# Block 1's second product in 512 columns, and a weight split spread over two steps

**Profiler page.** How to read it: one execution, slowest core, us unless ns; L and a number is a source line. 1 busy time by engine, 2 the same in 40 slices (tenths; PEclk the granted TensorE clock), 3 DMA queues, 4 the chain that set the end, 5 groups by cost and what they waited for, 6 DMA issues and landing times.

```text
span 207.4 us, 3447 instructions
## 1 busy us (share of the span) xinstructions
PE 202.8 (98%) x1127; PEld 174.5 (84%) x1127; DVE 162.5 (78%) x342; ACT 147.3 (71%) x258; POOL 140.7 (68%) x124
## 2 busy tenths in 40 slices
PE   7999999999999999999999999999999999999993
PEld 3778898998888888888888888888888888888993
DVE  7798998675998979697988868697877868485555
ACT  3369897969687795959798695967779596837300
POOL 2545697589596795949496794939597693905950
PEclk9999999999999999999999999999999999999999
DMA  6998840000000000000000000000020202014025
GB/s 202 327 408 284 267 175 0 5 0 0 0 3 2 0 0 2 0 0 0 0 3 0 0 2 0 3 0 2 0 101 0 101 0 101 0 41 161 3 101 202
DMA packets 5344, 12.94 MB, mean 62 GB/s; under 512 B 722, under 2 KB 1106, under 8 KB 5332
## 3 DMA queue, kind: packets, MB, share of 16 engines
q1 hardware_dynamic: 5186, 12.72, 17.0%
q10 hardware_dynamic: 146, 0.07, 0.1%
HBM read 8.60 MB, written 4.19 MB: 62 GB/s over the span
## 4 chain that ended last, share of the span: by engine, by line
PE 92%; DVE 4%; POOL 1%; issue 1%; POOLq 1%; DVEq 0%
PE ps_h L840 42%; PE ps_o L870 11%; PE ps_h L870 10%; PE ps_o L858 7%; PE ps_n L821 7%; PE ps_h L875 6%; PE ps_o L875 6%; PE ps_h L807 2%; PE ps_o L801 1%; POOL gated L290 1%; PE ps_h L795 1%; DVE X L788 1%; DVE gated L782 1%; POOLq L54 1%; DVE X L628 1%
## 5 line engine op out<-in xcount | busy, mean ns | idle before, releaser
L597 DVE TENSOR_TENSOR g_lo<-ps_h,g_hi 128x512 fp32r<-128x512 f32 x64 | 43.6, 685 | 27.5 <-ACT g_hi L480 27.4
L309 POOL TENSOR_TENSOR norm<-norm,rows 128x1024 f32<-128x1024 f32 x13 | 31.3, 2405 | 33.1 <-DVE norm L585 33.1
L477 ACT ACTIVATE ps_h<-ps_h,cond 128x512 f32<-128x512 f32 x64 | 42.3, 661 | 15.2 <-PE ps_h L840 12.5
L840 PE MATMUL ps_h<-n_hi,w_hi 128*128 128x512 f32 x128 | 50.2, 392 | 0.0
L840 PE MATMUL ps_h<-n_hi,w_lo 128*128 128x512 f32 x128 | 50.1, 391 | 0.0
L480 ACT ACTIVATE g_hi<-ps_h 128x512 fp32r<-128x512 f32 x64 | 38.3, 599 | 2.0
L840 PE MATMUL ps_h<-n_lo,w_hi 128*128 128x512 f32 x128 | 39.7, 391 | 0.0
L297 POOL TENSOR_TENSOR gated<-gated,gates 128x1024 f32<-128x1024 f32 x12 | 28.9, 2410 | 6.9 <-DVE gated L613 6.9
L303 POOL TENSOR_TENSOR gated<-gated,gateb 128x1024 f32<-128x1024 f32 x12 | 28.8, 2403 | 0.5 <-issue 0.3
L840 PEld LDWEIGHTS ps_h<-n_lo,w_hi 128*128 128x128 f32 x128 | 24.0, 188 | 5.4 <-DVE n_lo L592 0.3
L840 PEld LDWEIGHTS ps_h<-n_hi,w_hi 128*128 128x128 f32 x128 | 24.1, 188 | 4.8 <-issue 0.3
(11 more groups left out here) (87 smaller groups left out, 311.9 us busy)
## 6 DMA issues: line engine op xcount, KB each, us to landing
X<-x SPq DMA_DIRECT2D x7, 512.0 KB, 5.9
y<-X SPq DMA_DIRECT2D x7, 512.0 KB, 2.6
w<-ssm_bwd_w SPq DMA_DIRECT2D x4, 256.0 KB, 6.8
w<-ff_w SPq DMA_DIRECT2D x4, 256.0 KB, 5.6
adaw<-ada_w SPq DMA_DIRECT2D x3, 256.0 KB, 4.4
adaw<-ffada_w SPq DMA_DIRECT2D x3, 256.0 KB, 6.1
X<-x SPq DMA_DIRECT2D x2, 256.0 KB, 3.1
b2s<-b SPq DMA_DIRECT2D x1, 384.0 KB, 7.6
```

What stands on the lines that cost most here:

```text
L309: nc.gpsimd.tensor_tensor(nt, nt, shift[f].unsqueeze(1).broadcast_to([P, NT, D]), ALU.add).then_inc(s_norm, 1)
L477: nc.scalar.activation(ps_h[:, c, :], ps_h[:, c, :], func, bias=b1s[:, f * HC + c:f * HC + c + 1]).then_inc(s_gelu, 1)
L597: nc.vector.tensor_tensor(g_lo[q][:, c, :], ps_h[:, c, :], g_hi[q][:, c, :].bitcast(F32), ALU.subtract).then_inc(s_glo, 1)
L840: last = nc.tensor.matmul(ps_h[:, c, :], w1_block(w, k, c), n[:, k, :], start=(m == 0), stop=(m == len(terms) - 1))
```

**Old kernel.**

| what | value |
|---|---|
| median time | 209.58 us |
| the profiled execution: its time / its span | 209.19 us / 207.4 us |
| TensorE (PE) busy | 202.8 us, 98% |
| VectorE (DVE) busy | 162.5 us, 78% |
| ScalarE (ACT) busy | 147.3 us, 71% |
| GpSimd (POOL) busy | 140.7 us, 68% |
| chain that ended last | PE 92%, DVE 4%, POOL 1% |
| second product, 256 columns, high part (L858) | 120 matmuls, mean 285 ns |
| wide second product, 512 columns (L870, into ps_o) | 96 matmuls, mean 403 ns |
| GpSimd multiplication by the gate (L297) | 12, mean 2410 ns |
| GpSimd addition of the gated bias (L303) | 12, mean 2403 ns |

**Reference program.**

```python
norm = layernorm(x) * (1 + scale) + shift;  norm = where(m, norm, 0)
fwd  = gelu(norm @ ssm_w1 + ssm_b1) @ ssm_w2 + ssm_b2      # exact gelu
bwd  = gelu(norm @ bwd_w1 + bwd_b1) @ bwd_w2 + bwd_b2      # the two flips cancel
x    = x + gate_msa * where(m, fwd + bwd, 0)
ff   = gelu_tanh((layernorm(x) * (1 + scale_mlp) + shift_mlp) @ ff_w1 + ff_b1) @ ff_w2 + ff_b2
out  = x + gate_mlp * ff
```

**Patch.**

`WIDE0` becomes 1: block 1's second product, made in step 2, is now wide too, its low half is copied by ScalarE (`low_part(1, j)`, behind the weight copies) and joined by VectorE (`join`, behind `scale_rows(4)`), and GpSimd multiplies block 1 by the gate and adds the bias in step 3 in whole blocks. Step 2's first product doesn't wait for a join (`behind_plain`). GpSimd's remainders of `w1[1]` stay in step 3, those of `w2[1]` move to step 4.

```diff
--- before.py
+++ after.py
@@ -35,7 +35,7 @@
 BT = NT * P
 BW = NT * D
 EPS = 1e-6
-WIDE0 = 2
+WIDE0 = 1
 HEAD = 2
 PARTS = ((0, 2), (2, 1), (3, 1))
 HALF = KD * D
@@ -341,22 +341,18 @@
             split_lo(w2_lo[0], w2[0], w2_hi[0], 1, s_whi, 4)
 
 
-            def step(i, q, fprev, fnext, plain=False, tail=False, split=False):
-
-
-                if plain:
-                    add_bias(i - 2, q, fprev, 1)
-                else:
-                    times_gate(i - 2, q, fprev)
+            def step(i, q, fprev, fnext, tail=False, split=0):
+
+
+                times_gate(i - 2, q, fprev)
                 if not tail:
                     reciprocal_std(i + 2, q)
                     neg_mean_rstd(i + 2, q)
-                if not plain:
-                    add_gated_bias(i - 2, q, fprev)
-                if split:
-                    for h in range(2):
+                add_gated_bias(i - 2, q, fprev)
+                for h in range(2):
+                    if split == 1:
                         split_lo(w1_lo[1], w1[1], w1_hi[1], h, s_wsplit_hi, 1 + h)
-                    for h in range(2):
+                    if split == 2:
                         split_lo(w2_lo[1], w2[1], w2_hi[1], h, s_wsplit_hi, 3 + h)
                 if not tail:
                     add_shift(i + 2, fnext)
@@ -385,10 +381,9 @@
             neg_mean_rstd(4, 0)
             add_bias(0, 0, 0, 1)
 
-            add_bias(1, 1, 0, 0)
             add_shift(4, 0)
-            step(3, 1, 0, 0, plain=True, split=True)
-            step(4, 0, 0, 0)
+            step(3, 1, 0, 0, split=1)
+            step(4, 0, 0, 0, split=2)
             step(NB - 3, 1, 0, 0)
             step(NB - 2, 0, 0, 1)
             step(NB - 1, 1, 0, 1)
@@ -534,6 +529,8 @@
                 split_hi(w1_hi[1], w1[1], s_w1l[1], h)
             for h in range(2):
                 split_hi(w2_hi[1], w2[1], s_w2l[1], h)
+            for j in range(2):
+                low_part(1, j)
             with act.Fori(1, PAIRS - 1) as k:
                 step(2 * k + 1, 1, 0, 0)
                 step(2 * k + 2, 0, 0, 0)
@@ -606,8 +603,8 @@
                     ps_o[:, 2 * j:2 * j + 2, :], gate[f].unsqueeze(1).broadcast_to([P, 2, D]),
                     ALU.mult).then_inc(s_gated, 2)
 
-            def join(b, q, j):
-                if j == 0:
+            def join(b, q, j, first=False):
+                if j == 0 and not first:
                     dve.wait_ge(s_res, b - 1)
                 dve.wait_ge(s_side, 2 * (b - WIDE0) + (j + 1))
                 nc.vector.tensor_tensor(gated[q][:, 2 * j * D:(2 * j + 2) * D].rearrange("p (t d) -> p t d", d=D),
@@ -753,9 +750,9 @@
             g_low(2, 0, 2)
             g_low(2, 0, 3)
             n_low(3, 1)
-            gate_half(1, 1, 0, 0, first=True)
             scale_rows(4, 0)
-            gate_half(1, 1, 0, 1)
+            for j in range(2):
+                join(1, 1, j, first=True)
             with dve.Fori(1, PAIRS - 1) as k:
                 step(2 * k + 1, 1, 0, 0)
                 step(2 * k + 2, 0, 0, 0)
@@ -886,11 +883,11 @@
                         transposes(i + 1)
                     second_product(i - 1, 1 - q, fprev, t, first=first)
 
-            def step(i, q, f, fprev):
+            def step(i, q, f, fprev, behind_plain=False):
 
 
                 for c in range(HC):
-                    first_product(i, q, f, c, after_wide=True)
+                    first_product(i, q, f, c, after_wide=not behind_plain)
                 transposes(i + 1)
                 wide_product(i - 1, 1 - q, fprev)
 
@@ -924,7 +921,7 @@
             embed(ps_o[:, 2, :], 0, 2, s_adag[0])
             embed(ps_o[:, 3, :], 1, 2, s_adag[1]).then_inc(s_emb, 1)
             plain_step(1, 1, 0, 0, behind=2, first=True)
-            plain_step(2, 0, 0, 0)
+            step(2, 0, 0, 0, behind_plain=True)
             with pe.Fori(1, PAIRS) as k:
                 step(2 * k + 1, 1, 0, 0)
                 step(2 * k + 2, 0, 0, 0)
```

**Forecast.** The prediction took TensorE to bound the kernel where the change acts, busy for all of steps 2, 3 and 4. With no new wait, 209.58 - 0.19 = 209.39 us; it predicted 209.4 us, range 209.0 to 209.8.

**Effect.** New time over old: 1.0098, so slower.

The changed kernel takes 211.60 us (median of five runs, 211.19 to 211.88) where the kernel before takes 209.58 us (209.15 to 209.95 in the five runs beside it): a ratio of 1.0098, 95% interval 1.0082 to 1.0113. It is slower by 2.02 us.

A forecast was written before the change was run, and what follows sets the result against it.

The forecast's parts named there:

- Step 2 shrinks from 12.10 to 11.91 us: TensorE in step 2: 48 products of 256 columns become 16 of 512 and 16 of 256, a gain of 0.19 us.
- Block 1's copies and joins come in time for step 3: Step 3's chunk 2: second join ends near 45.9 us, TensorE starts near 46.6, so about 0.7 us slack and no wait.
- GpSimd's work fits, 11.4 us of 11.9 in steps 3 and 4: GpSimd: 3.5 us more and 2.73 less in step 3, 2.73 more in step 4; tight, but it fits.
- The way to the other side: Block 1's copies or joins, or a normalised block, come late; TensorE stands still about 0.7 us: 210.1 us; slower: chance 0.11.

**Why the prediction was wrong.**

The prediction was 209.4 us, with 209.0 to 209.8 us as its range; the kernel takes 211.6 us, 1.0% more than before.

- *Step 2 shrinks from 12.10 to 11.91 us.* Right: 11.90 us. With the w2 subtractions left out of the changed kernel the whole gain shows in the time: 209.29 us against 209.52 us, ratio 0.9985 (0.9973 to 0.9996).
- *Block 1's copies and joins come in time for step 3, with some 0.7 us of slack.* Right: the second join ended at 46.77 us and TensorE began chunk 2 of step 3 at 47.55 us, without a wait.
- *GpSimd's work fits, 11.4 us of 11.9 in steps 3 and 4, so the rest goes on as before.* This is the step that failed. The sum itself was not far off: GpSimd was busy for 10.75 us in step 3, and for 10.09 us in step 4, with 1.4 us of its weight subtractions running on into step 5; and GpSimd was late for nobody. But the sum asked only whether GpSimd finishes in time, and put at nothing what its work does to VectorE at that moment. In step 4 VectorE adds block 1's update to x (the residual) in four operations that read both `gated` and `X` from SBUF. The first three of them each let one GpSimd operation pass: they ended 0.3 us behind the addition of the gated bias and behind the two subtractions that make the remainder of w2 (the w2 subtractions). The residual took 5.22 us instead of 2.87, the joins behind it were late, and TensorE waited 1.58 us for them at chunk 2 of step 5, which grew from 11.91 to 13.82 us.
- *The way to the other side.* The prediction named late copies or joins of block 1, or a normalised block that GpSimd delivers late, at 210.1 us. It was the joins of block 3, and none of GpSimd's outputs, and the wait was 1.58 us and not 0.7.

The main cause is that GpSimd's work and VectorE's residual of block 1 hold each other up, and that the residual now meets three GpSimd operations, the bias addition and both w2 subtractions, where it met the bias addition alone: it takes 5.22 us instead of 2.87, and the joins behind it come too late for TensorE. What brings the three together is the wide form. It gives GpSimd a whole-block multiplication and addition of block 1 in step 3 where one half addition stood, 3.5 us more; the move of the w2 subtractions frees 2.73 us there, and the wide form uses that up. The runs show both halves of this. With the wide form kept and the w2 subtractions left out the time was 209.29 us. With only the subtractions moved, in the kernel before, it was 209.62 us (ratio 0.9995 to 1.0024): GpSimd came 2 us earlier in step 4 than in the changed kernel, its bias addition was over when the residual began, and the residual took 3.47 us, which the slack of the joins still covered. With the wide form and both splits in step 3, as before the change, it was 211.45 us; there the residual of block 0 met all four subtractions and took 5.43 us, and step 4 was the long one, 14.00 us. With the changed kernel's residual of block 1 made in one operation (its mask left out) the time fell to 210.53 us.

The Trainium skill, page "SBUF — State Buffer", section "Who interferes with whom", states that a VectorE instruction with two SBUF inputs contends with a GpSimd instruction that reads SBUF, and that one with at most one SBUF input, outside the modes that use two ports, does not. The section "Summary: rules for kernel authors" of that page of the Trainium skill adds that the one that comes second blocks until the first is through. By that rule the residual and the scaling are held and a VectorE subtraction that reads one operand from PSUM is not. The traces agree: the first three operations of the residual took 1.97, 1.51 and 1.51 us beside GpSimd's where 0.47 us is their time alone, while the 64 subtractions `g_lo<-ps_h,g_hi` kept a mean of 685 ns in both kernels, with GpSimd busy for 68% of either span.

The sum of the trace: 0.94 us in the first 32 us, -0.20 us in step 2, 0.06 us in steps 3 and 4 and 1.91 us in step 5 make 2.71 us of the 2.7 us between the two profiled spans. The longer start doesn't come of the wide form as such: with the wide form kept and the w2 subtractions left out, step 2 began at 31.96 us, the same as before the change. Without the start the trace explains 1.77 us of the 2.02 us between the medians; where the other 0.25 us lie is open, and single runs of the same kernel differ by more than that (211.19 to 211.88 us).

**What to carry to other kernels.**

An engine's busy sum says whether work fits a stage, not whom it meets there: before moving work to GpSimd, look at which VectorE operations run in that stretch and whether they read two operands from SBUF. A row of short VectorE operations beside a row of GpSimd operations paid a turn for each here (1.51 us instead of 0.47), and one long operation in place of the four won back half of the loss. Work that fits TensorE's step can still cost: 3.5 us more on GpSimd in step 3 set its weight subtractions against VectorE's residuals in either order that was tried, and TensorE waited 1.6 or 1.8 us for the joins behind them. The sign stood in the trace of the kernel before: the residual's 32 operations had a median of 0.476 us and a longest of 1.686 us, so some of them were being held already.

**What the runs showed of the hardware beyond that.**

- Either engine can be the one that is held. When VectorE's residual was one operation, GpSimd's subtractions of 128x512 took 2.28 and 2.27 us instead of 1.28; when it was four short ones, they took 1.47 us and VectorE paid most.
- The time from the start to step 2 differed by up to 0.96 us between profiled executions with the same start code: 31.94, 31.96, 31.96, 32.27, 32.84 and 32.90 us in the six traces of this study. The three late ones are traces of kernels with the wide form, as is one of the early ones; six traces don't settle whether that is chance, and what sets the start was not tested.
